# Attention's joints reordered: the last numerators, the copies of x, and the waits for constants

**Profiler page.** One profiled execution on the slowest core, in us unless ns is written; L12 is line 12 of the kernel. 1 busy time (PEld: TensorE's weight loads), 2 busy tenths in 40 slices (PEclk: granted clock), 3 DMA queues, 4 the chain that ended last, 5 costly groups with the idle time before them and its releaser, 6 DMA issues. The chain is left out here.

```text
span 3368.3 us, 43523 instructions
## 1 busy us (share of the span) xinstructions
PE 3165.1 (94%) x17408; PEld 2754.0 (82%) x17408; DVE 1886.9 (56%) x2955; ACT 972.4 (29%) x1717; POOL 432.7 (13%) x254
## 2 busy tenths in 40 slices
PE   6999989999899999899995999889997999899998
PEld 6997779987799878898874887668886888688886
DVE  5227563367853578544755876577855876631111
ACT  3222223322233222321112553145512454011110
POOL 3333221200222102111110000110001000010000
PEclk9999999999999999999997999889998999999999
DMA  6666646565465564677546667857686766865552
GB/s 237 260 230 244 206 158 252 213 223 177 168 230 225 194 213 159 232 304 292 201 131 222 240 230 260 317 203 252 235 328 240 258 242 235 333 240 193 194 193 100
DMA packets 226840, 763.28 MB, mean 227 GB/s; under 512 B 18256, under 2 KB 116816, under 8 KB 175440
## 3 DMA queue, kind: packets, MB, share of 16 engines
q1 hardware_dynamic: 147024, 684.97, 55.0%
q10 hardware_dynamic: 73984, 58.73, 5.2%
q0 software_dynamic: 5632, 16.80, 1.3%
HBM read 567.47 MB, written 192.97 MB: 226 GB/s over the span
## 5 line engine op out<-in xcount | busy, mean ns | idle before, releaser
L59 PE MATMUL att_ps<-att_w,att_act_hi 128*128 128x256 f32 x2048 | 598.7, 292 | 0.0
L60 PE MATMUL att_ps<-att_w,att_act_hi 128*128 128x256 f32 x2048 | 584.0, 285 | 0.0
L61 PE MATMUL att_ps<-att_w,att_act_lo 128*128 128x256 f32 x2048 | 583.9, 285 | 0.0
L59 PE MATMUL mix_o_ps<-mix_down_w,mix_h_hi 128*128 128x512 f32 x1024 | 410.7, 401 | 58.4 <-DVE mix_h_lo L1578 46.0
L59 PE MATMUL att_ps<-att_act_hi,att_w 128*128 128x512 f32 x1024 | 407.0, 397 | 21.4 <-issue 17.6
L59 PE MATMUL mix_hy_ps<-mix_xT_hi,mix_up_w 128*128 128x512 f32 x1024 | 402.6, 393 | 9.2 <-DVE mix_xT_lo L1650 9.2
L61 PE MATMUL mix_o_ps<-mix_down_w,mix_h_lo 128*128 128x512 f32 x1024 | 405.1, 396 | 0.0
L60 PE MATMUL mix_o_ps<-mix_down_w,mix_h_hi 128*128 128x512 f32 x1024 | 404.7, 395 | 0.0
L61 PE MATMUL att_ps<-att_act_hi,att_w 128*128 128x512 f32 x1024 | 402.4, 393 | 0.0
L60 PE MATMUL att_ps<-att_act_lo,att_w 128*128 128x512 f32 x1024 | 401.6, 392 | 0.0
L61 PE MATMUL mix_hy_ps<-mix_xT_hi,mix_up_w 128*128 128x512 f32 x1024 | 400.4, 391 | 0.0
(11 more groups left out here) (200 smaller groups left out, 5035.2 us busy)
## 6 DMA issues: line engine op xcount, KB each, us to landing
mix_up_w<-w_split SPq DMA_DIRECT2D x128, 1024.0 KB, 5.1
mix_down_w<-w_split SPq DMA_DIRECT2D x64, 2048.0 KB, 7.7
att_w<-w_att SPq DMA_DIRECT2D x52, 2048.0 KB, 8.2
w_split<-attk_stage_pair SPq DMA_DIRECT2D x64, 1024.0 KB, 4.9
attk_stage_raw<-w_ffn SPq DMA_DIRECT2D x64, 512.0 KB, 9.1
w_att<-att_w SPq DMA_DIRECT2D x12, 2048.0 KB, 11.0
att_xa<-x SPq DMA_DIRECT2D x32, 512.0 KB, 4.2
both_x<-w_kvqp SPq DMA_DIRECT2D x16, 1024.0 KB, 8.1
```

The source lines that it names most:

```text
L59: pe.matmul(out, w_hi, x_hi, start=start, stop=False)
L60: pe.matmul(out, w_hi, x_lo, start=False, stop=False)
L61: return pe.matmul(out, w_lo, x_hi, start=False, stop=stop)
```

**Timings so far.**

| | before |
|---|---|
| median of the runs | 3368.94 us |
| the profiled execution's own time | 3370.07 us |
| its span | 3368.3 us |
| TensorE busy (matmul) | 3165.1 us, 94% |
| VectorE busy | 1886.9 us, 56% |
| ScalarE busy | 972.4 us, 29% |
| idle time before the turns of x (L946) | 59.6 us |
| idle time before the projection's matmuls (L59) | 21.4 us |
| granted clock of TensorE, mean | 0.973 |

**Reference program.**

```python
def attn(x, w_qkv, w_proj, b_proj):              # x is layernorm(x)
    q, k, v = split(x @ w_qkv.T)                 # to heads: (b, h, 32, n)
    q, k = relu(q), relu(k)
    v_pad = pad(v, one row of 1.0)
    vk = einsum('bhen,bhdn->bhed', v_pad, k)
    out = einsum('bhed,bhdn->bhen', vk, q)
    out = out[:, :, :-1] / (out[:, :, -1:] + 1e-15)
    return out @ w_proj.T + b_proj
x = x + attn(layernorm(x), ...)
x = x + wkv(layernorm(x), ctx)                   # a scan over time, per channel
x = x + ffn(layernorm(x))                        # on the better half of the rows of each batch
```

**Change tried.** Five orders of work are altered. On TensorE the projection's first product comes before the numerators of unit 15, and the high and low copies of output tile 0 come at the start of unit 15. In the first group of a batch the copies of turned tile t+1 are written down in slot t, where they were in slot t+1. The loading and normalising of tile 2 of the next batch come at the end of the projection, and the addition of output row 7 comes one slot later. At the start, the identity has a semaphore of its own and is loaded second; constants are awaited at the places where they are used. The projection's first products wait for the unit that last used their PSUM bank, where they waited for unit 15. GpSimd's powers move along with the statistics that they serve, and its wait for constants goes to the first unit of q.

```diff
+        ident_ready = m.sem("ident_ready")
...
-            for s in range(2):
-                load_xa(0, s)
+            load_xa(0, 0)
+            sp.dma_start(ident[:], ident_in).then_inc(ident_ready, 16)
+            load_xa(0, 1)
             load_raw(0)
-            sp.dma_start(ident[:], ident_in).then_inc(const_in, 16)
+            load_raw(1)
             sp.dma_start(mask[:], consts_mask).then_inc(const_in, 16)
-            load_raw(1)
...
-                        if g == 0 and t + 2 < TT:
+                        if g == 0 and t + 2 < TT and (t or b == 0):
                             load_xa(b, t + 2)
...
+                    if i == 14 and b + 1 < B:
+                        load_xa(b + 1, 2)
@@ VectorE @@
-            dve.wait_ge(const_in, 112)
-            dve.tensor_tensor(wu_col[:], w_col[:], wu_col[:], ALU.add).then_inc(start_set, 1)
-            dve.tensor_copy(tok_i[:], tok[:]).then_inc(start_set, 1)
-            dve.wait_ge(start_set, 3)
+            low_xt(0, 0)
...
+                        if b == 0 and g == 0 and t == 5:
+                            dve.wait_ge(const_in, 96)
+                            dve.tensor_tensor(wu_col[:], w_col[:], wu_col[:], ALU.add).then_inc(start_set, 1)
+                            dve.tensor_copy(tok_i[:], tok[:]).then_inc(start_set, 1)
+                            dve.wait_ge(start_set, 3)
...
-                        if g == 0 and (t >= 1 or b == 0):
-                            low_xt(b, t)
+                        if g == 0 and t + 1 < TT:
+                            low_xt(b, t + 1)
                         if t:
                             low_kv(b, g, t - 1)
                         elif g:
                             low_kv(b, g - 1, TT - 1)
-                        if b and g == 0 and t == 0:
+                        if b and g == 0 and t == 1:
                             add_x1(b - 1, 7)
-                        if g == 0 and t + 2 < TT:
+                        if g == 0 and t + 2 < TT and (t or b == 0):
                             stats_a(b, t + 2)
                             norm_a(b, t + 2)
...
+                    if u == 15:
+                        low_o(b, 0)
                     dve.wait_ge(q_hi_ready, n + 1)
...
                     if u:
                         attend(b, u - 1)
-                    if u == 15:
-                        low_o(b, 0)
...
                     if i == 15 and b + 1 < B:
                         low_xt(b + 1, 0)
+                        stats_a(b + 1, 2)
+                        norm_a(b + 1, 2)
@@ ScalarE @@
-            act.wait_ge(start_set, 3)
+            high_xt(0, 0)
...
-                        if g == 0 and (t >= 1 or b == 0):
-                            high_xt(b, t)
+                        if g == 0 and t + 1 < TT:
+                            high_xt(b, t + 1)
...
+                    if b == 0 and u == 0:
+                        act.wait_ge(start_set, 3)
                     if u == 1:
                         head_blocks_high(b, KT - 1)
+                    if u == 15:
+                        high_o(b, 0)
                     high_q(b, u)
...
-                    if u == 15:
-                        high_o(b, 0)
@@ TensorE @@
-                    pe.wait_ge(q_lo_ready, b * 16 + 16)
+                    last = max(u for u in range(UNITS) if (b * 64 + 64 + u) % 3 == h)
+                    pe.wait_ge(q_lo_ready, b * 16 + last + 1)
...
-            pe.wait_ge(const_in, 112)
+            pe.wait_ge(ident_ready, 16)
             turn_xa(0, 0)
...
+                project(b, 0)
                 numerator_denominator(b, 15)
                 for i in range(16):
...
-                    project(b, i)
+                    if i:
+                        project(b, i)
```

More of the change, by code:

```diff
@@ L731, in _ @@
             low_w(1)
-            pool.wait_ge(const_in, 112)
-            pool.wait_ge(start_set, 3)
             for b in range(B):
@@ L749, in _ @@
                         low_w(9 + u // 2)
+                    if b == 0 and u == 0:
+                        pool.wait_ge(const_in, 96)
+                        pool.wait_ge(start_set, 3)
                     if u in (2, 4):
@@ L758, in _ @@
                 for i in range(16):
+                    if i == 15 and b + 1 < B:
+                        deviation_a(b + 1, 2)
                     if i >= 3 and i % 4 in (3, 0):
```

**Forecast.** The prediction took TensorE, busy 94% of the span, to set the end. Its terms, 9 + 15 + 4 + 4 = 32 us slower, gave 3400 us, range 3382 to 3416, with chance 0.84 of slower.

**Effect.** New time over old: 1.0124, so slower.

| | after |
|---|---|
| median of four runs | 3413.52 us (3406.31 to 3415.44) |
| ratio to the kernel before | 1.0124, 95% interval 1.0109 to 1.0138 |
| the profiled execution's own time | 3406.31 us |
| its span | 3404.5 us |
| TensorE busy (matmul) | 3172.8 us, 93% |

A forecast was written before the change was run, and what follows sets the result against it.

The forecast's parts named there:

- The ring: First group of each batch: turn, ScalarE's copy, low copy, subtractions, statistics and normalisation form one loop, 6.8 us a slot against 4.63.
- The start: First batch: five turns in the loop lose 2.2 us each, less about 2 from the earlier start: 9 us slower.
- The three later joints: Starts of batches 2 to 4: the loop outweighs the row-7 wait won back, about 5 us lost at each, 15.
- The statistics of tile 2: On VectorE ahead of row 6's addition: they delay the first product at two joints by 2 us, 4 lost.
- The projection: First product's 4.4 us wait goes, about 6 us comes before the second; net 1 us lost each, 4 in all.
- the sum of 32: Whole kernel: start 9, three joints 15, statistics 4 and projection 4 make it 32 us slower, 3400 us.
- The way to the other side: Batch starts: TensorE's slot hides the loop, removed start and row-7 waits count whole, about 3349 us; chance of faster 0.10.

**Why the prediction was right, and where its terms were off.**

The prediction said slower, 3400 us (3382 to 3416); measured were 3413.5. The main cause is the one it named. At the start of each batch eight tiles of x are normalised by VectorE, turned (transposed) by TensorE and copied out as a high part by ScalarE and a low part by VectorE. Copying a turned tile one slot earlier put its low copy in front of the normalisation of the next tile, in a program that VectorE works through in order. Turn, high copy, low copy, normalisation and next turn became one ring, 6.97 us a slot where VectorE alone needed 4.63. With VectorE's normalisation put ahead of that copy again, and all the rest of the change kept, the kernel took 3364.2 us, ratio 0.9992 to the kernel before, where the change as made has 1.0124. The kernel before with nothing but the copies moved took 3400.8 us, ratio 1.0101.

- The ring was forecast at 6.8 us from durations in the trace before (its four links add up to 6.7); it measured 6.97. This step held.
- The start was forecast 9 us slower, five turns in the ring at 2.2 us each less about 2 us back from an earlier first turn, and was 11.6. In the first batch six turns sit in the ring, not five; they took 43.6 us for 31.2, so 12.4 more. The first turn did come 6.2 us sooner (7.86 us for 14.10), but the second turn waits for the first tile's low copy, which stands on VectorE behind the second tile's normalisation. That one waited for GpSimd's power until 16.83 us and then took 4.98 us beside GpSimd's subtraction. So the second turn came at 23.09 us for 23.85, and 0.8 us was won.
- The three later joints, the first groups of batches 2 to 4, were forecast 5 us each, 15; the trace has 4.2, 6.9 and 5.8, together 16.9.
- The statistics of tile 2, put ahead of the addition of output row 6 on VectorE, were forecast to delay two products by 2 us each. They cost nothing that counts: the two waits of 1.32 us became 1.39 and 1.43.
- The projection was forecast 4 us slower in all: the removed 4.4 us wait of the first product comes back as one of about 6 ahead of the second. The mechanism was right, the term too small. TensorE waited 8.30 us in the first batch and 6.07 in the others, 26.5 for 17.6, so 8.9 us more. By the forecast's own numbers 6 less 4.4 is 1.6 us a batch and not the 1 that it put down. What it left out is that in the first batch the low copy that ends the wait takes 3.44 us, not 1.2, while GpSimd subtracts; in the trace before the same copy had taken 3.32. The stretches with the projections in them grew by 5.6 to 8.9 us, by which kernel without the new order they are held against.
- These terms make 37.4 us, less 1.1 us behind attention: the 36.2 us of the profiled execution, to rounding. That the sum of 32 came so near is partly luck: 4 us forecast for the statistics did not come, and 4.9 us at the projection were not forecast. The median rose by 44. A second execution of the changed kernel, 3416.1 us, had its additional time mostly behind attention, which the prediction had not thought of; its cause is open.

The way to the other side, a ring hidden by TensorE's own work in the slot, did not come: in one slot of the second batch TensorE's products end at about 494.9 us, and the turn at 497.67 had to wait 2.71 us. But what it would have brought is real: with the ring broken, the three later joints took 46 us each for 51 before, 15 us gained, of which the projection's new wait takes back 8.9.

The Trainium skill, in "PSUM — Partial Sum Buffer", section "Engine vs sequencer instructions", says that the queues of ScalarE, VectorE and GpSimd are strictly first in, first out, and that matmuls start in program order. The traces agree: one exchange of neighbouring groups in VectorE's program moved the time by 49 us (3413.5 to 3364.2), and a product whose input was complete at 494.1 us stood until 498.51 behind a turn.

**What to carry to other kernels.**

Before a step of a software pipeline is moved a slot earlier, write down for one slot what each engine does in order, and follow the waits around: if the step waits for something that waits for the step that now stands behind it, one slot costs the sum of the latencies instead of the busiest engine's work (here 6.97 us instead of 4.63). If a consumer is moved ahead, look whether its producer has to move ahead too: here the same early copies, with the normalisation ahead of them, took 3364.2 us instead of 3413.5. And where a wait is taken from the front of a chain of one long operation after another (here denominator, reciprocal, multiplication and copy), look at when the chain's last member ends: work put before its start delays it. Here a wait of 4.41 us became one of 6.07 or 8.30.

**What the runs showed of the hardware.**

Half-rate matmuls can follow waits that are short. The kernel after, busy times by stretch (columns: stretch in us and its length; busy us and instructions of TensorE, its weight loads, VectorE, ScalarE and GpSimd; granted clock; DMA share and GB/s):

```profile
479.00:482.00 3.00, 0.00 (x0) 0.00 (x0) 2.20 (x7) 0.00 (x0) 1.10 (x2) 0.96 0.48 198
483.00:485.00 2.00, 2.00 (x10) 2.00 (x11) 0.00 (x0) 0.13 (x1) 0.00 (x0) 0.50 0.00 0
485.00:487.00 2.00, 2.00 (x12) 2.00 (x11) 1.07 (x1) 1.23 (x3) 0.00 (x0) 0.50 0.54 133
489.00:491.00 2.00, 0.99 (x10) 0.85 (x9) 0.96 (x2) 0.00 (x0) 0.55 (x1) 1.00 0.00 0
491.00:493.00 2.00, 2.00 (x20) 2.00 (x19) 0.11 (x1) 1.17 (x3) 0.00 (x0) 1.00 0.19 23
499.00:501.00 2.00, 2.00 (x12) 2.00 (x11) 1.15 (x2) 1.16 (x3) 0.00 (x0) 0.50 0.56 168
```

Behind a wait of 5.89 us the clock is at 0.50, the lower level of 1.2 GHz; it is back at 1.00, 2.4 GHz, from 489 on; and behind a wait of 2.71 us before the turn at 497.67 it is at 0.50 again. Not every such wait brings it: behind one of 2.72 us before the turn at 951.30 the clock stayed at 1.00 until 957. In the ring, where each tile's turn, copies and normalisation follow one another, slow products cost little: the slot from 497.67 on kept its 6.96 us. A turn at the lower clock takes 1.97 us for 1.09 and lengthens its slot from 6.97 to 7.83 us (482.87 to 490.70); five slots of the trace are of that length, about 4 us more in all. The Trainium skill, in "TensorE: Matmul & The Clock Gate", section "What's actually happening", says that half rate is the resting state and activity lifts it; the falls behind waits agree.

In the first batch of the kernel after, VectorE's low copy of an output tile took 1.22 us alone (at 362.63 us) and 3.44 us (at 376.40) while GpSimd subtracted out of SBUF, from 374.24 on. The Trainium skill, in "SBUF — State Buffer", section "Who interferes with whom", says that a VectorE instruction with two SBUF inputs contends with a GpSimd instruction that reads SBUF; both of these are such (VectorE reads att_o and att_w, GpSimd both_x and att_act_hi), and the lengths agree.
